# One decay product and one output eviction per pair of heads in a Mamba-2 scan

### What does this kernel compute?

```python
def step(h, inp):
    x_t, dt_t, B_t, C_t = inp
    dA = jnp.exp(dt_t * A)
    h = h * dA[:, :, None, None] + (dt_t[:, :, None] * x_t)[..., None] * B_t[:, None, None, :]
    y = jnp.einsum('bhpn,bn->bhp', h, C_t)
    return (h, y)
...
y = jnp.moveaxis(ys, 0, 1) + xs * D[None, None, :, None]
y = y.reshape(Bt, L, D_INNER)
y = y * jax.nn.silu(z)
y = y * jax.lax.rsqrt(jnp.mean(jnp.square(y), axis=-1, keepdims=True) + EPS) * norm_w
return y @ out_proj_w.T
```

### Which lines change?

G of both heads of a pair is one multiplication of 256 columns, issued at the head of each even slot from 2 on; it reads the two exponentials side by side and a masked product that is now written twice (`spm`, `spmB`). The outputs of the two heads go to the two partition halves of one PSUM bank, and one operation over 128 partitions evicts them in the odd slots, with `D` as a column for each pair.

```diff
+        o = a16.take(256); G16P = A16[:, o:o + 256]
+        G16 = [A16[:, o:o + 128], A16[:, o + 128:o + 256]]
...
+        o = a32.take(256); spm2 = A32[:, o:o + 256]
+        spm = A32[:, o:o + 128]
+        spmB = A32[:, o + 128:o + 256]
...
+        o = a32.take(256); DexP = A32[:, o:o + 256]
+        Dex = [A32[:, o:o + 128], A32[:, o + 128:o + 256]]
...
+                B.dr("v")
+                vsp = B.E("v", lambda e: e.tensor_tensor(spmB, ps[2][:, 128:256], tri32[:, :], ALU.mult),
+                          inc=s_v)
...
+                    if s >= 2 and (s - 2) % 2 == 0 and s - 2 < 32:
+                        vv = B.E("v", lambda e: e.tensor_tensor(
+                            G16P, DexP, spm2, ALU.mult),
+                            waits=[(s_s, sD[s - 1]), (s_v, vsp)], inc=s_v)
+                        vG[s - 2] = vG[s - 1] = vv
                     if s >= 2:
                         hh = s - 2
-                        ybk = 4 + hh % 2
+                        ybk = 4 + (hh // 2) % 2
...
-                        if hh >= 2:
-                            w0.append((s_v, vevac[hh - 2]))
+                        if hh >= 4:
+                            w0.append((s_v, vevac[hh - 4]))
...
-                    if s >= 1 and s - 1 < 32:
-                        hh = s - 1
-                        vG[hh] = B.E("v", lambda e, hh=hh: e.tensor_tensor(
-                            G16[hh % 2], Dex[hh % 2], spm, ALU.mult),
-                            waits=[(s_s, sD[hh]), (s_v, vsp)], inc=s_v)
...
-                        vevac[hh] = B.E("v", lambda e, hh=hh, ybk=ybk, rows=rows, xsrc=xsrc:
-                                        e.scalar_tensor_tensor(
-                            yq[rows, (hh // 2) * 128:(hh // 2) * 128 + 128], xsrc,
-                            P("Drep", 32)[rows, hh:hh + 1], ps[ybk][rows, 0:128],
-                            ALU.mult, ALU.add), waits=[(s_t, tslot[s])], inc=s_v)
-                        guard(ybk, s_v, vevac[hh])
+                        if hh % 2 == 1:
+                            p2 = hh // 2
+                            ybk2 = 4 + p2 % 2
+                            vv = B.E("v", lambda e, p2=p2, ybk2=ybk2, qo=qo:
+                                     e.scalar_tensor_tensor(
+                                yq[:, p2 * 128:p2 * 128 + 128], xbc[p2][:, qo:qo + 128],
+                                P("DrepP", 16)[:, p2:p2 + 1], ps[ybk2][:, 0:128],
+                                ALU.mult, ALU.add), waits=[(s_t, tslot[s])], inc=s_v)
+                            vevac[2 * p2] = vevac[2 * p2 + 1] = vv
+                            guard(ybk2, s_v, vv)
```

More of the change, by code:

```diff
@@ L118, in fm_vec, with _mk_DP @@
     return np.ascontiguousarray(np.asarray(v, np.float32).reshape(nch, 128).T)
+def _mk_DP(I):
+    Dv = np.asarray(I["L0_attn_D"], np.float32).reshape(32)
+    DP = np.zeros((128, 16), np.float32)
+    for p in range(16):
+        DP[0:64, p] = Dv[2 * p]
+        DP[64:128, p] = Dv[2 * p + 1]
+    return DP
 def build_consts():
@@ L182, in build_program @@
     sel16 = al("sel16", [128, 64], F16)
-    prm = al("prm", [128, 488], F32)
+    prm = al("prm", [128, 504], F32)
     prm32r = al("prm32r", [32, 4], F32)
@@ L195, in build_program @@
     PV = {}
-    _pb = Bump(488)
+    _pb = Bump(504)
     for name, w in [("ln1w", 8), ("ln1b", 8), ("ln2w", 8), ("ln2b", 8),
@@ L653, in mamba_stage @@
         o = a16.take(64); btm16 = A16[:, o:o + 64]
-        G16 = []
-        for _ in range(2):
-            o = a16.take(128); G16.append(A16[:, o:o + 128])
+        o = a16.take(256); G16P = A16[:, o:o + 256]
+        G16 = [A16[:, o:o + 128], A16[:, o + 128:o + 256]]
         Cd16 = []
@@ L683, in mamba_stage @@
         o = a32.take(32); dAt = A32[0:64, o:o + 32]
-        o = a32.take(128); spm = A32[:, o:o + 128]
+        o = a32.take(256); spm2 = A32[:, o:o + 256]
+        spm = A32[:, o:o + 128]
+        spmB = A32[:, o + 128:o + 256]
         e1 = []
@@ L687, in mamba_stage @@
             o = a32.take(128); e1.append(A32[:, o:o + 128])
-        Dex = []
-        for _ in range(2):
-            o = a32.take(128); Dex.append(A32[:, o:o + 128])
+        o = a32.take(256); DexP = A32[:, o:o + 256]
+        Dex = [A32[:, o:o + 128], A32[:, o + 128:o + 256]]
         o = a32.take(128); rstd2 = A32[:, o:o + 128]
@@ L848, in mamba_stage @@
                            waits=[(s_s, bc_done)], inc=s_t)
-                vsp = B.E("v", lambda e: e.tensor_tensor(spm, ps[2][:, 128:256], tri32[:, :], ALU.mult),
-                          waits=[(s_t, tms)], inc=s_v)
+                B.E("v", lambda e: e.tensor_tensor(spm, ps[2][:, 128:256], tri32[:, :], ALU.mult),
+                    waits=[(s_t, tms)], inc=s_v)
+                B.dr("v")
+                vsp = B.E("v", lambda e: e.tensor_tensor(spmB, ps[2][:, 128:256], tri32[:, :], ALU.mult),
+                          inc=s_v)
                 B.dr("v")
@@ L1004, in mamba_stage @@
                         B.dr("v")
-                    if s >= 1 and s - 1 < 32:
-                        hh = s - 1
-                        vG[hh] = B.E("v", lambda e, hh=hh: e.tensor_tensor(
-                            G16[hh % 2], Dex[hh % 2], spm, ALU.mult),
-                            waits=[(s_s, sD[hh]), (s_v, vsp)], inc=s_v)
                     if s >= 2:
                         hh = s - 2
-                        ybk = 4 + hh % 2
-                        rows = slice(64, 128) if hh % 2 == 1 else slice(0, 64)
-                        xsrc = xbc[hh // 2][(64 if hh % 2 else 0):(128 if hh % 2 else 64), qo:qo + 128]
-                        vevac[hh] = B.E("v", lambda e, hh=hh, ybk=ybk, rows=rows, xsrc=xsrc:
-                                        e.scalar_tensor_tensor(
-                            yq[rows, (hh // 2) * 128:(hh // 2) * 128 + 128], xsrc,
-                            P("Drep", 32)[rows, hh:hh + 1], ps[ybk][rows, 0:128],
-                            ALU.mult, ALU.add), waits=[(s_t, tslot[s])], inc=s_v)
-                        guard(ybk, s_v, vevac[hh])
+                        if hh % 2 == 1:
[8 more added lines that the diff above has]
+                            guard(ybk2, s_v, vv)
                         if hh % 2 == 1:
@@ L1325, in make_inputs @@
             np.asarray(I["L0_attn_D"], np.float32).reshape(1, 32), (128, 32))),
+        "p_DP": _mk_DP(I),
     }
```

### What does the profiler show before the change?

One profiled execution on the slowest core, in us unless ns is written; L12 is line 12 of the kernel. 1 busy time (PEld: TensorE's weight loads), 2 busy tenths in 40 slices (PEclk: granted clock), 3 DMA queues, 4 the chain that ended last, 5 costly groups with the idle time before them and its releaser, 6 DMA issues.

```text
span 9230.7 us, 108466 instructions; the slowest of 8 cores (9184.6 to 9230.7 us)
## 1 busy us (share of the span) xinstructions
PE 5174.3 (56%) x22944; PEld 2268.5 (25%) x22944; DVE 4577.5 (50%) x12271; ACT 1895.4 (21%) x3892; POOL 60.0 (1%) x117
## 2 busy tenths in 40 slices
PE   0068898434434435335235334334347898888888
PEld 0023333212112112112112112112123343333333
DVE  2046655555555554554654654554552222356564
ACT  0023333211211211112112112112112222223232
POOL 1000000000000000000000000000000000000000
PEclk6589999655655656556556556556558999999988
DMA  9953343100100101002002002002004444444433
GB/s 184 212 146 119 121 124 119 54 1 24 40 1 26 38 1 46 18 1 63 1 1 63 1 1 63 1 1 63 1 17 130 128 135 135 125 130 128 128 119 121
DMA packets 191295, 653.00 MB, mean 71 GB/s; under 512 B 21328, under 2 KB 46032, under 8 KB 179408
## 3 DMA queue, kind: packets, MB, share of 16 engines
q1 hardware_dynamic: 174528, 590.40, 20.7%
q0 software_dynamic: 16176, 55.66, 4.0%
HBM read 629.56 MB, written 72.09 MB: 76 GB/s over the span
## 4 chain that ended last, share of the span: by engine, by line
PE 38%; DVE 35%; issue 14%; DMA 7%; DVEq 3%; ACT 2%; ACTq 0%; SPq 0%; POOL 0%; POOLq 0%
PE ps L243 38%; DVE arena L579 4%; DVE arena L574 4%; DVE arena L1016 4%; DVE arena L775 4%; DVE hstate L1027 3%; DVE arena L583 3%; DVEq L92 3%; DVE arena L976 2%; DVE arena L989 2%; DVE arena L998 2%; DVE arena L1106 1%; DMA cffn<-arena 1%; DMA arena<-wffn 1%; ACT arena L1091 1%
## 5 line engine op out<-in xcount | busy, mean ns | idle before, releaser
L243 PE MATMUL ps<-arena,wk 128*128 128x512 f16 x15552 | 3581.8, 390 | 1051.3 <-DMA wk<-cffn 486.9
L243 PEld LDWEIGHTS ps<-arena,wk 128*128 128x128 f16 x15552 | 1520.0, 100 | 3105.5 <-issue 1534.1
L243 PE MATMUL ps<-arena 128*64 128x128 f16 (+1 forms) x1568 | 455.7, 291 | 1698.9 <-DVE arena L1016 1261.8
L1043 ACT ACTIVATE arena<-arena 128x128 f32<-128x128 f32 x1024 | 316.5, 309 | 2800.2 <-DVE arena L976 2800.2
L976 DVE TENSOR_SCALAR arena<-ps,arena 128x128 f32<-128x128 f32 x1024 | 358.8, 350 | 836.2 <-PE ps L243 752.0
L574 DVE SCALAR_TENSOR_TENSOR arena<-arena,prm,ps 128x512 f32<-128x512 f32 x512 | 382.0, 746 | 623.5 <-ACT arena L572 535.1
L243 PEld LDWEIGHTS ps<-arena 128*64 128x64 f16 (+1 forms) x1568 | 198.7, 127 | 1962.5 <-issue 1904.3
L569 ACT ACTIVATE arena<-ps,prm 128x512 f32<-128x512 f32 x512 | 351.8, 687 | 526.8 <-DVE arena L579 520.7
L579 DVE SCALAR_TENSOR_TENSOR arena<-arena,prm 128x512 f32<-128x512 f32 x512 | 384.1, 750 | 54.7 <-DVE arena L574 1.8
L243 PE MATMUL ps<-arena,ones 128*128 128x128 f16 (+1 forms) x832 | 247.0, 338 | 286.6 <-ACT arena L1091 156.7
L982 DVE TENSOR_TENSOR arena<-arena,ps 64x128 f16<-64x128 f16 x1024 | 285.5, 279 | 183.1 <-DVE arena L976 100.1
(11 more groups left out here) (122 smaller groups left out, 3701.9 us busy)
## 6 DMA issues: line engine op xcount, KB each, us to landing
wk<-cffn SPq DMA_DIRECT2D x512, 512.0 KB, 3.7
wk<-cm SPq DMA_DIRECT2D x256, 512.0 KB, 3.7
wk<-cip SPq DMA_DIRECT2D x136, 512.0 KB, 3.6
wk<-cop SPq DMA_DIRECT2D x64, 512.0 KB, 3.9
arena<-wffn POOLq DMA_DIRECT2D x16, 1024.0 KB, 15.2
cffn<-arena SPq DMA_DIRECT2D x16, 1024.0 KB, 9.9
arena<-wm POOLq DMA_DIRECT2D x16, 1024.0 KB, 12.0
cm<-arena SPq DMA_DIRECT2D x16, 1024.0 KB, 5.8
```

The costliest lines, as they stand in the source:

```text
L243: e.matmul(a, l, r, start=st, stop=sp, tile_position=tp),
L1043: sD[s] = B.E("s", lambda e, s=s: e.activation(Dex[s % 2], e1[s % 2], AF.Exp), waits=[(s_v, ve1[s])], inc=s_s)
```

### What were the times without the change?

| what | value |
|---|---|
| three runs | 9397.17, 9395.91, 9232.31 us (median 9395.91) |
| the profiled execution, its own time | 9232.31 us |
| its span in the profile, slowest core | 9230.7 us |
| TensorE matmul busy | 5174.3 us (56%) |
| VectorE busy | 4577.5 us (50%) |
| ScalarE busy | 1895.4 us (21%) |
| chain that ended last | PE 38%, DVE 35%, issue 14%, DMA 7% |

### What was predicted before the run?

It took the ring of waits between VectorE and TensorE, neither full, to bound the scan: 9232 us less 380 us (0.74 us times 512 pairs) plus 10 us for the second masked product gives 8860 us, range 8700 to 9040.

### Faster or slower?

Run time went down by 2.6%.

| what | before | after |
|---|---|---|
| the profiled execution, its own time | 9232.31 us | 8968.91 us |
| median of all executions (lowest to highest) | 9359.95 us (9210.37 to 9732.67, 14) | 9075.97 us (8958.12 to 9369.3, 12) |
| TensorE matmul busy | 5174.3 us | 5114.6 us |
| VectorE busy | 4577.5 us | 4337.8 us |
| ScalarE busy | 1895.4 us | 1895.4 us |

The ratio after to before is 0.9737, 95% interval 0.9703 to 0.9771: faster by 2.6%, about 245 us.

A forecast was written before the change was run, and what follows sets the result against it.

The forecast's parts named there:

- 380 us from the pairs: In the scan's loop, 0.62 to 0.86 us saved per pair, say 0.74, times 512 pairs.
- TensorE and VectorE wait for each other in a ring: In the scan, G releases the output matmuls, their end the next head's line 976; closed once per head, 1.45 us.
- A G of 256 columns: On VectorE, one G per pair should take about 0.42 us, saving 0.15 us per pair.
- one eviction of 0.34 us goes: On VectorE, 64 or 128 partitions take the same time, so one whole output eviction per pair goes, 0.34 us.
- The operation that goes: The output eviction no longer needed on VectorE, counted in the pair's sum as a full 0.34 us less.
- The second head's first operation does not wait: Line 976 of a pair's second head: G is ready, TensorE finishes early; old idle of 1.58 us per pair goes.
- one bare trip of 1.45 us stays: Per pair, G stands directly ahead of line 976 with nothing between, so one round trip of 1.45 us is added back.
- half of the 0.24 us ahead of G goes: VectorE's idle ahead of G: pair 5.75 us if it stays, 5.51 if it goes; 0.74 us saving taken between.
- The strongest way to the other side: TensorE, in order, finishes second head's matmuls late; line 976 waits 1.20 us, pair about 6.8, kernel near 9440 us; slower: 0.03.

### Why was the prediction right in direction and too large in size?

The main cause of the measured outcome, 2.6% faster: in the scan's loop of 512 head pairs, a pair takes 5.70 us instead of 6.15. Three quarters of it come from the paired eviction: with it alone the kernel took 9041 us against 9219 us, 178 us and 0.33 us per pair less, and on top of the paired G it brought 0.33 us as well (6.03 to 5.70 us). About 0.23 us of that is that the odd head's eviction now overlaps its neighbours on VectorE. The pairing of G brings the rest, 0.12 us, because the trip (from a G over the output matmuls on TensorE to the next head's first VectorE operation) that it hid for the second head of a pair came back, bare, for the first.

The forecast was 8860 us, 372 us less than before (380 us from the pairs, 10 us back for the second copy of the masked product); measured were about 245 us less. Point by point:

- TensorE and VectorE wait for each other in a ring, and the order around G sets the time: right. With G moved ahead of the eviction and the state updates, the same operations took 8507 to 8512 us, 455 us less than the change.
- A G of 256 columns takes about 0.42 us, and one eviction of 0.34 us goes: right as durations (0.425 us; 0.35 us less per pair).
- The operation that goes saves its 0.34 us: right number, wrong reason. With the even head's eviction left out of the kernel before and nothing else changed, the pair stayed at 6.14 us: that operation lay inside a trip, and idle time took its place (1.45 us instead of 1.20). In the change no trip covers it any more, and still it is worth only 0.10 us: with G paired and each head's own eviction kept, the second head's first operation followed the even head's eviction without idle time and came 2.32 us after the first head's; with the eviction gone, 0.38 us of idle time stand there and 2.22 us pass. The other 0.23 us come from the odd head's eviction. On partitions 64 to 127 it stood apart from its neighbours on partitions from 0 (it began after G had ended, the state update after it had ended); the one over 128 partitions overlaps both, and from the second head to the next pair's first 3.70 us fell to 3.47. With the eviction paired alone there is a further 0.10 us: TensorE has one wait less between G and the odd head's matmul, and with an idle wait put back there the pair took 5.92 us instead of 5.82 and the kernel 66 to 81 us more. The change does not have this gain; from the end of G to its first matmul pass 0.36 us, as before.
- The second head's first operation does not wait, one bare trip of 1.45 us stays, and half of the 0.24 us ahead of G goes: this is the step that failed. It booked 0.13 + 0.12 = 0.25 us less idle time per pair. Measured, the three idle times of a steady pair were 1.20, 0.38 and 0.24 us before, and the same after; over the span, idle time ahead of a head's first operation was 836 us and is 829 us. The bare trip is shorter than forecast (1.20 us; it holds two matmuls, the one of the forecast held three), but the second head keeps 0.38 us, and G its 0.24 us. The 0.38 us are no trip: they are five wait instructions of VectorE's queue, 0.07 us apart, the first for the end of the operation before, the others met. With two of them left out and the decisive one put last, the kernel took 8793 us, 175 us less than the change. With G paired alone the forecast held at this place: the second head waited 0.00 to 0.04 us in steady pairs, because the queue passed its waits while the even head's eviction ran. The change took that eviction away as well, which left the waits bare.
- What the forecast did not look at: pairs that are not steady. In the pair in which the next chunk's prefix sums are formed (in 24 of the 32 chunks), the time rose from 7.37 to 7.68 us in the mean over all chunks; there the sums had filled part of the old trip (0.61 us idle instead of 1.23). In the first pair of a chunk, whose trip stood bare before as well (1.12 us idle in both kernels), the larger G took it from 4.08 to 4.41 us. A steady pair fell from 6.22 to 5.65 us. Against its 0.57 us less, these two lose 0.88 + 0.90 us in each of 32 chunks, 57 us.
- The strongest way to the other side, that TensorE would not finish the second head's matmuls early, did not come true: from first head to second 3.69 us fell to 2.22.

So 0.74 us per pair were forecast and 0.57 came in steady pairs, 0.17 x 512 = 87 us short, and another 57 us went in the two unsteady pairs of each chunk: together 144 us, roughly the 127 us that are missing. The pair from which the forecast was read took 6.37 us, 0.22 more than the mean; that does not enter the saving.

What is argued and not shown by a run of its own: that the start partition is what kept the odd head's eviction apart. The kernel before bears it out. The same instruction for the even head, from partition 0, began 0.21 us after the start of a G of 0.29 us, inside it (5133.88 and 5133.67 in its timeline); for the odd head, from partition 64, 0.31 us after the start of a G of 0.28 us; over the whole trace the medians are the same, 0.21 and 0.31 us. The Trainium skill, "VectorE: DVE Perf Modes", section "Two Vector instructions with no wait between them", gives a model by which an instruction with an operand that starts in another quadrant of 32 partitions than the last one in the same memory starts only when all earlier ones have finished; these rows agree with it.

### What carries over to other kernels?

In a ring of two engines, ask of each operation whether it stands on the ring or in the shadow of a trip: 175 us of VectorE work in the shadow were worth nothing, and the same operations in an order that filled the trip were worth 455 us. Issue what releases the other engine first, and put the work that nobody waits for behind it. Count the waits ahead of an operation on the ring too, put the one that comes last at the end of the list and drop those that others imply. Before an operation is taken out, see which waits are passed while it runs: here 0.34 us of work covered waits, and taking it out brought 0.10 us.

### What was not expected of the hardware?

- A wait that is already met is not free where it stands on the ring: 0.07 us each on VectorE (five in 0.38 us) and 0.10 us on TensorE (pair 5.82 to 5.92 us with one more). Where an operation runs meanwhile such waits cost nothing here: four waits behind the even head's eviction left 0.00 us of idle time. The Trainium skill, "VectorE: DVE Perf Modes", section "The DRAIN you can't avoid", tells of a chain in which a semaphore after each operation cost nothing extra; no run here repeats that chain. Here the waits are instructions of their own ahead of an operation, and two fewer per operation, with the decisive one last, took 175 us off.
- Two neighbouring VectorE operations overlap or stand apart by where their partitions start: 0.20 us from start to start against 0.31 us for G and the eviction behind it, and 0.26 against 0.39 us for that eviction and the state update. That the start partition is the cause is argued, as said above.
- 64 and 128 partitions cost the same (343 and 332 ns), so pairing halves of the partitions halves the count.
